# Cross-attention on one core: row maxima sent per group of four heads, a lag of eleven steps, and side work on other steps

### What does this kernel compute?

```python
Q = relu(x @ Wq.T + bq); K = relu(ctx @ Wk.T + bk); V = relu(ctx @ Wv.T + bv)
scores = einsum('bhqd,bhkd->bhqk', heads(Q), heads(K)) / sqrt(16)
scores = where(key_mask == 0, NEG, scores)        # key_mask: sum of the ctx row is not 0
scores = where(causal == 0, NEG, scores)
attn = softmax(scores) * query_mask               # query_mask: sum of the x row is not 0
out = merge(einsum('bhqk,bhkd->bhqd', attn, heads(V))) + x
return gamma * (out - mean(out)) / (std(out, ddof=1) + 1e-8) + beta
```

### Which lines change?

The maxima are gathered, turned and sent for each group of four heads (four times per batch) and not for each half of the batch (twice); the transposed steps run 11 steps behind the scores and not 16; the side jobs stand on other steps, and SyncE's and GpSimd's lists and the pieces of the layer norm follow them. The loads of gamma and beta go from ahead of the loop into its second round. Two small VectorE operations go: the query mask is taken in the operation that makes the output factor, and the halving of the mean in the one that makes the shift.

```diff
-LAG = 16
+LAG = 11
...
-SIDE = {0: ("VS", 0), 1: ("M", 1), 2: ("K", 0), 4: ("O", 0), 5: ("Q", 0), 7: ("V", 0), 8: ("V", 1), 9: ("V", 2),
-        10: ("O", 1), 11: ("M", 0), 12: ("V", 3), 13: ("O", 2), 14: ("KM", 0), 15: ("K", 1), 17: ("Q", 1), 18: ("O", 3)}
-HIGH = {3: ("K", 0), 6: ("Q", 0), 16: ("K", 1), 18: ("Q", 1)}
-MASK_STEP = 12
-X_STEP = 16
-NORM = {2: 0, 3: 1, 5: 2, 6: 3, 7: 4, 8: 5, 11: 6}
-Y_STEPS = (12, 13, 14, 15)
+SIDE = {1: ("M", 3), 2: ("K", 0), 3: ("O", 1), 4: ("V", 0), 6: ("M", 0), 7: ("V", 1), 8: ("O", 2), 9: ("V", 2),
+        10: ("VS", 0), 11: ("M", 1), 12: ("Q", 0), 13: ("O", 3), 14: ("V", 3), 15: ("KM", 0), 16: ("M", 2), 17: ("K", 1),
+        18: ("O", 0), 19: ("Q", 1)}
+LAST = (("M", 3), ("O", 1), ("O", 2), ("O", 3))
+HIGH = {0: ("Q", 1, 0), 3: ("K", 0, 1), 13: ("Q", 0, 1), 18: ("K", 1, 1)}
+MASK_STEP = 14
+X_STEP = 12
+
+NORM = {15: (0, 1), 16: (1, 1), 17: (2, 1), 19: (3, 1), 1: (4, 2), 2: (5, 2), 4: (6, 2)}
+Y_STEPS = (5, 7, 9, 10)
...
-            def stack_maxima(b, hf):
-                sp.wait_ge(read["M"], nth("M", b, hf))
+            def stack_maxima(b, g):
+                sp.wait_ge(read["M"], nth("M", b, g))
                 for s in range(2):
-                    sp.dma_start(stack["Q"][b % 2][s * SUB + MAX_ROW:s * SUB + MAX_ROW + PARTS, hf * 4:hf * 4 + 4, :]
-                                 .bitcast(F32), max_rows[hf][s * 32:(s + 1) * 32, :]).then_inc(max_in[hf], 16)
+                    sp.dma_start(stack["Q"][b % 2][s * SUB + MAX_ROW:s * SUB + MAX_ROW + PARTS, 2 * g:2 * g + 2, :]
+                                 .bitcast(F32), max_rows[g % 2][s * 16:(s + 1) * 16, :]).then_inc(max_in[g % 2], 16)
...
             fix_rows(sp, 1)
-            load("G", (gamma_sb[:], gamma.partition_broadcast(P)), (beta_sb[:], beta.partition_broadcast(P)))
             for t in range(B + 1):
                 b = t + 1
                 if t >= 1:
-                    stack_maxima(t - 1, 1)
+                    stack_maxima(t - 1, 3)
                 if 1 <= t < B:
                     stack_half("Q", t, 1)
                 if b < B:
                     stack_half("K", b, 0)
-                    load_x(b)
-                    stack_half("Q", b, 0)
                 if t < B:
                     stack_maxima(t, 0)
+                    if b < B:
+                        load_x(b)
+                    if t == 1:
+                        load("G", (gamma_sb[:], gamma.partition_broadcast(P)), (beta_sb[:], beta.partition_broadcast(P)))
+                    stack_maxima(t, 1)
                 if b < B:
+                    stack_half("Q", b, 0)
                     write_mask(b)
                     stack_mask(b, 0)
+                    stack_mask(b, 1)
+                if t < B:
+                    stack_maxima(t, 2)
+                if b < B:
                     if b + 1 < B:
                         load_ctx(b + 1)
-                    stack_mask(b, 1)
                     stack_half("K", b, 1)
...
-            def maxima(b, hf):
...
-                for i in range(2):
-                    steps.add(v.tensor_reduce(pairs[:, :, :, i, 1], one[:, :, :, i, :], AX.X, ALU.max, negate=True))
+                steps.add(v.tensor_reduce(row_min[:, :, :, 1], one, AX.X, ALU.max, negate=True))
...
-                v.tensor_scalar(query_mask[b % 2][:], x_total[:], 0.0, None, ALU.not_equal).then_inc(query_ready, 1)
...
-                v.tensor_tensor(r[:], recip[:], query_mask[b % 2][:].unsqueeze(2).to_broadcast([P, NT, 4]),
-                                ALU.mult).then_inc(factor_ready, 1)
+                v.scalar_tensor_tensor(out=r[:], in0=x_total[b % 2][:].unsqueeze(2).to_broadcast([P, NT, 4]), scalar=0.0,
+                                       in1=recip[:], op0=ALU.not_equal, op1=ALU.mult).then_inc(factor_ready, 1)
...
-                    steps.add(v.tensor_scalar(mean[:], mean[:], 0.5, None, ALU.mult))
...
             def scores_t(b, j):
                 n = b * STEPS + j
-                if j % 10 == 0:
-                    pe.wait_ge(max_in[j // 10], (b + 1) * 32)
+                if j % GROUP_STEPS == 0:
+                    g = j // GROUP_STEPS
+                    pe.wait_ge(max_in[g % 2], (b * 2 + g // 2 + 1) * 32)
```

More of the change, by code:

```diff
@@ L109, in done @@
         self.wait()
-PER_BATCH = {"K": 2, "Q": 2, "V": NT, "O": GROUPS, "M": 2, "KM": 1, "VS": 1}
+PER_BATCH = {"K": 2, "Q": 2, "V": NT, "O": GROUPS, "M": GROUPS, "KM": 1, "VS": 1}
 def batch_of(job, t):
@@ L118, in batch_of @@
         return t + 1
-    return t - 1 if job[0] == "O" or job[:2] == ("M", 1) else t
+    return t - 1 if job in LAST else t
 def nth(kind, b, i=0):
@@ L164, in xattn @@
         block_max1 = sb("block_max1", [P, GROUPS, 8], F32)
-        row_min = sb("row_min", [P, 2, PAIRS // 2, NT], F32)
-        max_parts = [sb(f"max_parts{i}", [P, 2, PARTS, PAIRS // 2 * NT], F32R) for i in range(2)]
-        max_rows = [sb(f"max_rows{i}", [2 * PARTS * PAIRS // 2 * NT, P], F32) for i in range(2)]
+        row_min = sb("row_min", [P, 2, 2, NT], F32)
+        max_parts = [sb(f"max_parts{i}", [P, 2, PARTS, 2 * NT], F32R) for i in range(2)]
+        max_rows = [sb(f"max_rows{i}", [2 * PARTS * 2 * NT, P], F32) for i in range(2)]
         probs = sb("probs", [P, 2 * GROUP_STEPS, S], F32)
         oT = [sb(f"oT{i}", [P, S], F32) for i in range(2)]
-        x_total = sb("x_total", [P, NT], F32)
-        query_mask = [sb(f"query_mask{i}", [P, NT], F32) for i in range(2)]
+        x_total = [sb(f"x_total{i}", [P, NT], F32) for i in range(2)]
         recip = sb("recip", [P, NT, 4], F32)
@@ L178, in xattn @@
         stats = sb("stats", [P, NT, 6], F32)
-        mean = sb("mean", [P, NT], F32)
+        two_means = sb("two_means", [P, NT], F32)
         gap = sb("gap", [P, NT], F32)
@@ L477, in _ @@
                 b = t + 1
+                if 1 <= t < B:
+                    low("Q", t, 1)
                 if b < B:
@@ L480, in _ @@
                 if t >= 1:
-                    addend(t - 1)
-                    residual(t - 1, 0)
+                    residual(t - 1, 1)
+                    residual(t - 1, 2)
+                if t >= 2:
+                    leave(t - 2)
                 if b < B:
@@ L485, in _ @@
                 if t >= 1:
-                    residual(t - 1, 1)
+                    residual(t - 1, 3)
                 if b < B:
                     value_sum(b)
-                if t >= 1:
-                    residual(t - 1, 2)
+                    low("K", b, 1)
+                if t < B:
+                    addend(t)
+                    residual(t, 0)
                 if b < B:
-                    low("K", b, 1)
                     values(b)
[L494 to L499, removed]
             pool.wait_ge(out_done, (B - 1) * 16)
@@ L551, in evacuate @@
                 elif kind == "M":
-                    if b >= 1:
-                        act.wait_ge(max_in[i], b * 32)
-                    nc.scalar.activation(max_rows[i][:], ps_side[0:64, 0:P], ACT.Copy).then_inc(read[kind], 1)
+                    if b * 2 + i // 2 > 0:
+                        act.wait_ge(max_in[i % 2], (b * 2 + i // 2) * 32)
+                    nc.scalar.activation(max_rows[i % 2][:], ps_side[0:2 * PARTS * 2 * NT, 0:P], ACT.Copy)\
+                        .then_inc(read[kind], 1)
                 elif kind == "KM":
@@ L593, in _ @@
                         copy_output(t - 1, GROUPS - 1)
+                    if m in Y_STEPS and t >= 2:
+                        scale_rows(t - 2, Y_STEPS.index(m))
+                    if m in HIGH and 1 <= t + HIGH[m][2] < B:
+                        high(HIGH[m][0], t + HIGH[m][2], HIGH[m][1])
                     job, b = side_of(t, m)
@@ L596, in _ @@
                         evacuate(job, b)
[L597 to L600, removed]
             for q in range(NT):
@@ L643, in step_max, with maxima @@
                     .then_inc(s_read, 1)
-            def maxima(b, hf):
-                first = block_max[:, 4 * hf:4 * hf + 4, 0:8].rearrange("p i (s c) -> p i s c", s=2)
-                second = block_max[:, 4 * hf:4 * hf + 4, 8:16].rearrange("p i (s c) -> p i s c", s=2)
-                one = block_max1[:, 2 * hf:2 * hf + 2, :].rearrange("p g (s i c) -> p g s i c", s=2, i=2)
+            def maxima(b, g):
+                n = nth("M", b, g)
+                first = block_max[:, 2 * g:2 * g + 2, 0:8].rearrange("p i (s c) -> p i s c", s=2)
+                second = block_max[:, 2 * g:2 * g + 2, 8:16].rearrange("p i (s c) -> p i s c", s=2)
+                one = block_max1[:, g, :].rearrange("p (s i c) -> p s i c", s=2, i=2)
@@ L649, in maxima @@
                 least = row_min[:].rearrange("p s i q -> p i s q")
-                pairs = row_min[:].rearrange("p s (g i) q -> p g s i q", g=2)
-                dve.wait_ge(s_read, b * STEPS + (hf + 1) * STEPS // 2)
+                dve.wait_ge(s_read, b * STEPS + (g + 1) * GROUP_STEPS)
                 steps.add(v.tensor_reduce(least[:, :, :, 3], first, AX.X, ALU.max, negate=True))
```

(32 more changed lines are left out.)

### Where does the old version spend its time?

How to read it: one execution, slowest core, us unless ns; L and a number is a source line. 1 busy time by engine, 2 the same in 40 slices (tenths; PEclk the granted TensorE clock), 3 DMA queues, 4 the chain that set the end, 5 groups by cost and what they waited for, 6 DMA issues and landing times.

```text
span 443.9 us, 9687 instructions
## 1 busy us (share of the span) xinstructions
PE 373.5 (84%) x3752; PEld 201.1 (45%) x3752; DVE 314.8 (71%) x619; ACT 253.0 (57%) x349; POOL 215.9 (49%) x179
## 2 busy tenths in 40 slices
PE   2939829999999999999999999999999987878730
PEld 1514414555455545564446545554556444444310
DVE  0226915657788868986888688886898699886616
ACT  0422125666665676667656776676656765667731
POOL 8541333335615377706952675457562774052360
PEclk9978977999999999999999999999999999999985
DMA  6357354260425024521444043503460022001002
GB/s 192 91 178 197 99 145 164 96 172 5 141 95 188 15 88 145 183 71 53 166 143 125 6 168 136 178 5 129 149 186 24 33 97 70 6 3 50 0 15 81
DMA packets 28941, 45.34 MB, mean 102 GB/s; under 512 B 4288, under 2 KB 11104, under 8 KB 28896
## 3 DMA queue, kind: packets, MB, share of 16 engines
q1 hardware_dynamic: 26984, 39.88, 28.3%
q0 software_dynamic: 1008, 3.67, 2.4%
q10 hardware_dynamic: 904, 1.18, 1.2%
HBM read 14.03 MB, written 4.21 MB: 41 GB/s over the span
## 4 chain that ended last, share of the span: by engine, by line
PE 60%; ACT 14%; SPq 9%; issue 6%; DVE 5%; POOL 3%; ACTq 1%; DMA 1%; DVEq 0%; POOLq 0%
PE ps_o L871 14%; PE ps_side L781 11%; PE ps_t L840 10%; ACT probs L512 10%; PE ps_s L818 8%; PE ps_side L774 6%; SPq L306 5%; PE ps_s L848 3%; PE ps_side L796 3%; PE ps_t L848 3%; ACT oT L519 2%; DVE block_max L642 2%; SPq L263 2%; ACTq L263 1%; SPq L277 1%
## 5 line engine op out<-in xcount | busy, mean ns | idle before, releaser
L642 DVE TENSOR_REDUCE block_max<-ps_s 128x8 f32<-128x1024 f32 x160 | 193.9, 1220 | 72.5 <-PE ps_s L848 71.6
L512 ACT ACTIVATE probs<-ps_t 128x1024 f32<-128x1024 f32 x150 | 153.6, 1024 | 81.2 <-PE ps_t L848 79.7
L871 PE MATMUL ps_o<-probs,v_op 128*32 128x512 f32 (+3 forms) x1024 | 89.7, 445 | 5.2 <-ACT probs L512 5.2
L818 PE MATMUL ps_s<-stack_K,stack_Q 53*128 53x384 f32 (+3 forms) x512 | 81.4, 377 | 12.5 <-issue 7.7
L840 PE MATMUL ps_t<-stack_Q,stack_K 55*128 55x384 f32 (+2 forms) x480 | 70.1, 350 | 23.8 <-ACT probs L512 14.6
L818 PEld LDWEIGHTS ps_s<-stack_K,stack_Q 53*128 53x128 f32 x512 | 41.6, 189 | 70.8 <-issue 50.7
L460 POOL TENSOR_TENSOR acc<-acc,base 128x256 f32<-128x256 f32 x32 | 23.3, 730 | 73.6 <-DVE acc L685 72.5
L840 PEld LDWEIGHTS ps_t<-stack_Q,stack_K 55*128 55x128 f32 x480 | 39.5, 188 | 41.6 <-ACT probs L512 32.7
L419 POOL TENSOR_TENSOR parts_k<-proj_k,parts_k 128x512 fp32r<-128x512 f32 x14 | 17.8, 1273 | 71.4 <-ACT parts_k L537 71.4
L848 PE MATMUL ps_s<-triangle,select 64*128 64x128 bf16 (+1 forms) x680 | 45.9, 214 | 0.0
L781 PE MATMUL ps_side<-ctxT_sb,wk_sb 128*128 128x512 f32 x60 | 33.1, 679 | 9.2 <-POOL triangle L409 8.6
(11 more groups left out here) (103 smaller groups left out, 463.0 us busy)
## 6 DMA issues: line engine op xcount, KB each, us to landing
stack_K<-parts_k SPq DMA_DIRECT2D x96, 128.0 KB, 2.9
stack_Q<-parts_q SPq DMA_DIRECT2D x96, 128.0 KB, 2.9
ctxT_sb<-in_ctxT SPq DMA_DIRECT2D x8, 512.0 KB, 3.5
x_sb<-in_x SPq DMA_DIRECT2D x8, 512.0 KB, 4.0
xT_sb<-in_xT SPq DMA_DIRECT2D x7, 512.0 KB, 4.1
out<-y POOLq DMA_DIRECT2D x7, 512.0 KB, 3.4
xT_sb<-in_xT ACTq DMA_DIRECT2D x1, 512.0 KB, 4.7
stack_K<-scratch_mask SPq DMA_DIRECT2D x32, 8.0 KB
```

What stands on the lines that cost most here:

```text
L512: nc.scalar.activation(probs[:, slot:slot + 2, :], t_banks(b, j)[:], ACT.Exp, scale=SCALE).then_inc(p_ready, 1)
L642: v.tensor_reduce(dst, ps_s[n % 2][:].rearrange("p b (c k) -> p (b c) k", k=P), AX.X, ALU.max)\
L818: mm(banks[:, s, c:c + w], q_s[rows, pair, tile * P:(tile + 1) * P], k_s[rows, pair, 0:w], start=(k == 0), stop=False, skip_group_check=True)
L871: last = mm(ps_o[r * VC:(r + 1) * VC, S - w:S], v_op[b % 2][:, tile, 4 * group + r, :], probs[:, slot, c:c + w], start=(tile == 0), stop=( ...
```

### What were the times without the change?

| | before |
|---|---|
| median of 3 runs | 446.08 us (445.98 to 448.35) |
| profiled execution | 445.59 us, span 443.9 us |
| TensorE busy (matmul) | 373.5 us, 84% |
| VectorE busy | 314.8 us, 71% |
| ScalarE busy | 253.0 us, 57% |
| GpSimd busy | 215.9 us, 49% |

### What happened to the run time?

Slower: a run takes 6.1% more time than it did.

The kernel after the change takes 473.71 us (median of 4 runs, 472.37 to 475.61), the kernel before 446.31 us (with one run more than above). The ratio is 1.061, with a 95% interval of 1.056 to 1.066: slower by 27.4 us.

The account below looks back on a forecast made before the run. TensorE was taken to set the pace in the middle (busy 47.95 of 50 us). Terms -2 - 2 - 7 - 1 + 3.7 = -8.3 us from 446.1 gave 437.8 us; predicted 438 us, range 431 to 447.

Parts of the forecast that it names:

- VectorE's extra small operations roughly take the place of the two that go, and have room: VectorE, busy 40.55 of 50 us in the middle: added small operations about offset the two removed; no time counted.
- The waits for exponentials: Middle: TensorE's waits of 14.6 us in 25 places fall by about half through the new side-job table, saving 7 us.
- The start: Before the first transposed step: it starts some 9 us earlier, saving 2 us of idle time and 2 us of low clock.
- The turnings of the maxima: TensorE: 16 more turnings at 0.23 us each, costing 3.7 us.
- The tail: Stretch behind the last exponential to the end: stays as it was, no saving counted.
- five fewer transposed steps: Stretch of transposed steps alone, TensorE idle 1.04 of 5 us: five fewer, about 6 us of it, save 1 us.
- The way to a slower end that was named: SyncE's queue: third group's maxima wait behind the mask's round trip, 1.5 us in each of eight batches; 456.8 us; slower: 0.15.

### Why was the prediction wrong?

The main cause: the new places put small VectorE operations beside GpSimd operations that exclude them, and TensorE waits for VectorE. With two kinds of such collisions undone the kernel took 446.54 us in place of 473.71, which gives back 27.2 of the 27.4 us that the change cost.

**The step that failed** is "VectorE's extra small operations roughly take the place of the two that go, and have room". The room was judged by VectorE's busy time, 40.55 of 50 us; what GpSimd does beside the operations at their new places, and how long after them TensorE needs what they make, is no term of the sum. At the new places the same kinds of operation are held: the output factor rose from 409 to 741 ns on average, the second part of the maxima from 192 to 689 ns, one integer operation of the layer norm from 170 to 1404 ns. Together with the integer operation ahead of it (162 to 637 ns) these kept VectorE 43 us longer, against 21 us that went with the two operations taken out. And there was no slack behind them: in steps without products TensorE reaches the side bank 0.9 us after the output group was turned, and it needs the row maxima of step 0 for the scores of step 2. TensorE stood 20.0 us for output groups and 18.1 us for row maxima; before, it stood 4.8 us for row maxima and nowhere for an output group. In some rounds (a round is the 20 steps of one batch) the wait of 2.7 us was followed by a fall of the granted clock to 0.50, and rounds took 52.8 to 54.3 us with it, 51.2 us without, and 47.26 us before the change.

**How it was shown.** With ScalarE's coarse parts of K and Q, from which GpSimd's subtraction gets the fine ones, made right behind their projections, so that this subtraction no longer met the output factor, the kernel took 461.8 us and the waits for output groups went from 20.0 us to none. With the fourth piece of the layer norm moved behind the next row maxima it took 462.1 us, and the wait in each round but the last went from 2.7 to about 1.05 us. With both it took 446.5 us. So the shorter lag, the maxima per group and the new places, taken together and without these collisions, do not make the kernel slower; each by itself was not measured.

**The waits for exponentials** were forecast to give 7 us, and did: they fell from 14.6 to 6.2 us. The new waits do not merely hide them: with the collisions undone and GpSimd's two large operations for the addend of the output cut to 8 of 256 columns, which removed nearly all of TensorE's waits for VectorE, they were 5.7 us, against 15.4 in the old order with the same cut. What the new places and what the shorter lag gave was not separated.

**The start** was forecast to give 2 us of idle time and 2 us of clock, from a first transposed step 9 us earlier. It came 6.7 us earlier (56.71 against 63.44 us), because two of the K transfers ahead of the maxima held SyncE's queue for 2.60 and 2.89 us in place of 0.6: as long as the loads of gamma and beta had at the same time before (2.58 and 2.17), so that taking these out gained nothing there. TensorE also arrived there sooner, with five scores steps less to do, so the hole stayed: 7.9 us against 7.4, and a clock of 0.62 behind it. Neither term was earned.

**The turnings of the maxima** came as counted, 16 more, mostly of 0.27 to 0.28 us and not 0.23. The 3.7 us of TensorE's time did not show: with the two collisions undone it was busy 373.2 us, before the change 373.5. **The tail** stayed as forecast: 18.6 us from the last exponential to the end before, 18.4 us after. What five fewer transposed steps alone gave (1 us in the sum) was not separated.

**The way to a slower end that was named**, the third group's maxima late behind the mask's way through memory, did not happen: TensorE's only wait for a transfer of maxima is the one at the start. The rival with the right shape, VectorE held up by GpSimd, could be read before: the halving of the mean, a 128x4 operation, took 2.02 us on average, and the one behind it 0.15. In the middle it cost nothing there, as between 100 and 360 us TensorE waited for nothing but exponentials; once, at 374.6 us, TensorE stood 2.08 us behind it.

```profile
L703 DVE TENSOR_SCALAR mean<-mean 128x4 f32<-128x4 f32 x8 | 16.2, 2019 | 0.3
```

**The new order without its collisions.** When GpSimd's two large operations for the residual's addend were also cut to 8 of 256 columns, the kernel with both kinds of collision undone took 435.0 us, and the old order with the same cut 443.3 us: 8.3 us apart. That this is the size of the forecast sum (-8.3 us) is in part luck: the start's 4 us were not earned, and the turnings' 3.7 us did not show, and these two cancel. That an arrangement with all of GpSimd's work reaches this was not shown.

### What carries over to other kernels?

When side work moves, check for each small VectorE operation what GpSimd does in the microseconds around it at the new place; a duration measured at the old place holds only for the old neighbours. Busy share does not show slack: follow each moved piece to the engine that waits for it and count the microseconds between. A small operation that sometimes takes ten times as long as its neighbours is a warning even where nobody waits for it yet.

### What did the runs show of the hardware?

In the kernel after, a VectorE operation on 128x16 elements with both inputs in SBUF took 0.17 us alone and 1.12 or 2.24 us beside a GpSimd operation with two inputs, ending each time 0.03 to 0.04 us after the GpSimd operation. It was not only operations with two inputs in SBUF that were held: an integer one with one input, on 128x4 elements, took 1.82 us (170 ns elsewhere). Beside a GpSimd operation with one input, operations with two took their usual 0.15 to 0.16 us; this was seen in its last 0.28 us only. Reductions from PSUM kept their 1.22 us.

The same wait of 2.7 us was followed by a granted clock of 0.50 in one round (245 to 247 us) and by 1.00 throughout in another (296 to 300 us), so it cost 1.1 us more on the next K projection in the one (3.10 us) than in the other (1.98 us). Removing one of two waits thus need not give its whole length: with only the output groups' waits gone, TensorE's busy time rose by 6.0 us. The other round, its window and its projection:

```profile
298.00:300.00 2.00, 2.00 (x10) 0.86 (x10) 1.86 (x6) 1.11 (x2) 0.00 (x0) 1.00 0.60 206
```

```profile
297.60 1.98 PE L786 MATMUL ps_side<-ctxT_sb,wk_sb 128*128 128x512 f32 x4
```
